# Attention output computed token-major, normalised by 32 reciprocals, and transposed by TensorE

### Which function is being tuned?

```python
q = (x @ Wq).reshape(b, n, 32, 8)                 # x is layer-normalised
k, v = jnp.split(ctx @ Wkv, 2, axis=-1)           # each b, n, 32, 8
q, k = rope(q, pos), rope(k, pos)
w = softmax(einsum('bqhd,bkhd->bhqk', q, k) * 8 ** -0.5)
attn = einsum('bhqk,bkhd->bqhd', w, v).reshape(b, n, 256)
x = x + attn @ Wout + bout
```

### What does the change do?

The probabilities (transposed) become the stationary operand of `attend` and the values the moving one, so that tokens lie on the partitions of the output. For each pair of heads the values have 18 columns: 8 for each head, block-diagonal over the two heads' keys, and two of ones that give the two sums. A tile's output has 16 x 18 columns. `normalise` takes 32 reciprocals of each token and multiplies with them broadcast over 8 columns; the result is transposed by TensorE into bank 5 and copied by ScalarE into `oT`, from which `project_out` reads as before.

```diff
-        vb = sb("vb", P, 2, 2, 2, 272)
+        vb = sb("vb", P, 2, 2, HEADS // 2, VC)         # VC = 2 * HD + 2
-        rc = sb("rc", P, DIM)
+        rc = sb("rc", P, HEADS)
+        on = sb("on", P, DIM)
...
# ScalarE
+            def oT_copy(t):
+                act.wait_ge(oT_filled, t + 1)
+                wait(act, a_filled, t)
+                a.copy(oT[:], bank[5][:, 0:DIM]).then_inc(oT_ready, 1)
...                                                      # step
-                        for gr in (g0, g0 + 1):
-                            pT_copy(s - 1, gr)
+                        pT_copy(s - 1, g0)
+                        if out and g0:
+                            oT_copy(s - 2)
+                        pT_copy(s - 1, g0 + 1)
...                                                      # behind the last pT_copy of the last tile
+            oT_copy(TILES - 2)
+            oT_copy(TILES - 1)
...
# VectorE, normalise
-                v.reciprocal(rc[:], bank[4][:, DIM:2 * DIM]).then_inc(rc_done, 1)
+                src = bank[4][:, 0:HEADS // 2 * VC].rearrange("p (q c) -> p q c", c=VC)
+                v.reciprocal(rc[:].rearrange("p (q j) -> p q j", j=2), src[:, :, 2 * HD:VC]).then_inc(rc_done, 1)
                 dve.wait_ge(rc_done, t + 1)
-                v.tensor_tensor(oT[:], bank[4][:, 0:DIM], rc[:], ALU.mult).then_inc(oT_ready, 1)
+                wait(dve, oT_filled, t)
+                v.tensor_tensor(on[:].rearrange("p (q j d) -> p q j d", j=2, d=HD),
+                                src[:, :, 0:2 * HD].rearrange("p q (j d) -> p q j d", j=2),
+                                rc[:].rearrange("p (q j) -> p q j", j=2).unsqueeze(3).broadcast_to(
+                                    [P, HEADS // 2, 2, HD]), ALU.mult).then_inc(on_ready, 1)
...
# TensorE, attend
-                for half in range(2):
+                for q in range(HEADS // 2):
+                    i = 4 * (q % 8 // 2) + 2 * (q // 8) + q % 2
                     for b in range(2):
-                        for r in range(2):
-                            for g in range(GROUPS):
-                                c = 256 * r + 32 * (half * GROUPS + g)
-                                product(half, r, g, vb[:, p, b].rearrange("p r c -> p (r c)")[:, c:c + 32],
-                                        slice(64 * b, 64 * b + 64), half * P + b * 64)
-                    for r in range(2):
-                        for g in range(GROUPS):
-                            m = product(half, r, g, hone[:, r, :], slice(0, P), DIM + half * P)
+                        rows = slice(64 * b, 64 * b + 64)
+                        m = mm(bank[4][rows, q * VC:(q + 1) * VC], pT[:, i, rows], vb[:, p, b, q, :],
+                               start=True, stop=True)
                 m.then_inc(o_filled, 1)
+            def transpose_o(t):
+                pe.wait_ge(on_ready, t + 1)
+                wait(pe, x1_ready, t)
+                for k in range(KD):
+                    m = nc.tensor.transpose(bank[5][:, k * P:(k + 1) * P], on[:, k * P:(k + 1) * P], ident[:])
+                m.then_inc(oT_filled, 1)
...                                                      # step: behind transpose_p(s - 1, 1 - p, 2)
+                if out:
+                    transpose_o(s - 2)
...                                                      # behind the last step
+            transpose_o(TILES - 2)
+            attend(TILES - 1, 1, roped=False)
             for k in range(KD):
                 project_out(TILES - 2, k)
-            attend(TILES - 1, 1, roped=False)
-            pe.wait_ge(x1_ready, TILES - 1)
             pe.wait_ge(w12_ready, 2)
             expand(0)
+            transpose_o(TILES - 1)
             pe.wait_ge(b2_ready, 1)
             pe.wait_ge(e_ready, 4)
+            transpose_xl(1, 1)
             for k in range(KD):
                 project_out(TILES - 1, k)
-            transpose_xl(1, 1)
```

More of the change, by code:

```diff
@@ L36 @@
 XC = HC + SEQ
+VC = 2 * HD + 2
 def wait(eng, sem, value):
@@ L83, in build @@
         hmask_g = sb("hmask_g", P, 16)
-        hone = sb("hone", P, 2, 32)
         xa = sb("xa", P, TILES, DIM)
@@ L186, in build @@
         rc_done = sem("rc_done")
+        on_ready = sem("on_ready")
+        oT_filled = sem("oT_filled")
         oT_ready = sem("oT_ready")
@@ L489, in v_copy @@
                     for j in range(2):
[L490 to L494, removed]
+                        src = bank[6][64 * b:64 * b + 64, 0:DIM].rearrange("p (q j d) -> p q j d", j=2, d=HD)
+                        a.copy(vb[64 * j:64 * j + 64, p, b, :, HD * j:HD * j + HD], src[:, :, j, :])\
+                            .then_inc(v_ready, 1)
             def q_copy(t):
@@ L508, in xT_high, with step @@
                 a.copy(flat(xT[0]), bank[7][:, 0:3 * P]).then_inc(xT_split, 1)
-            def step(s, p, before=True, after=True, ahead=True):
+            def oT_copy(t):
+                act.wait_ge(oT_filled, t + 1)
+                wait(act, a_filled, t)
+                a.copy(oT[:], bank[5][:, 0:DIM]).then_inc(oT_ready, 1)
+            def step(s, p, before=True, after=True, out=True, ahead=True):
                 for g0 in (0, 2):
                     if before:
-                        for gr in (g0, g0 + 1):
-                            pT_copy(s - 1, gr)
+                        pT_copy(s - 1, g0)
+                        if out and g0:
+                            oT_copy(s - 2)
+                        pT_copy(s - 1, g0 + 1)
                     for gr in (g0, g0 + 1):
@@ L522, in step @@
                     k1_copy(s + 1)
-            act.wait_ge(consts_dve, 4)
+            act.wait_ge(consts_dve, 3)
             xT_high(0)
@@ L531, in _ @@
             step(0, 0, before=False)
-            step(1, 1)
+            step(1, 1, out=False)
             with act.Fori(1, 4) as i:
@@ L605, in _ @@
             v.memset(vb[:].rearrange("p a b c d -> p (a b c d)"), 0.0).then_inc(consts_dve, 1)
[L606 to L609, removed]
-                for r in range(2):
-                    m = v.memset(hv[:, r, r, b, :], 1.0)
-                m.then_inc(consts_dve, 1)
+            dve.wait_ge(consts_dve, 1)
+            for j in range(2):
+                ones_j = vb[64 * j:64 * j + 64].rearrange("p a b c d -> p (a b c) d")[:, :, 2 * HD + j:2 * HD + j + 1]
+                v.memset(ones_j, 1.0).then_inc(consts_dve, 1)
             def moments(st, L, t0, t1, var_scale, var_bias, step, base, done):
@@ L959, in project_qk @@
                 pe.wait_ge(xT_ready, t + 1)
-                wait(pe, oT_ready, t - 2)
+                wait(pe, on_ready, t - 2)
                 for k in range(KD):
@@ L1020, in attend @@
                 else:
[L1021 to L1024, removed]
-                for half in range(2):
-                    for b in range(2):
-                        for r in range(2):
-                            for g in range(GROUPS):
-                                c = 256 * r + 32 * (half * GROUPS + g)
-                                product(half, r, g, vb[:, p, b].rearrange("p r c -> p (r c)")[:, c:c + 32],
-                                        slice(64 * b, 64 * b + 64), half * P + b * 64)
-                    for r in range(2):
-                        for g in range(GROUPS):
-                            m = product(half, r, g, hone[:, r, :], slice(0, P), DIM + half * P)
-                m.then_inc(o_filled, 1)
+                    pe.wait_ge(on_ready, t)
+                for q in range(HEADS // 2):
+                    i = 4 * (q % 8 // 2) + 2 * (q // 8) + q % 2
+                    for b in range(2):
+                        rows = slice(64 * b, 64 * b + 64)
+                        m = mm(bank[4][rows, q * VC:(q + 1) * VC], pT[:, i, rows], vb[:, p, b, q, :],
+                               start=True, stop=True)
+                m.then_inc(o_filled, 1)
+            def transpose_o(t):
[4 more added lines that the diff above has]
+                m.then_inc(oT_filled, 1)
             def project_out(t, k, b=5):
@@ L1041, in project_out @@
                     pe.wait_ge(oT_ready, t + 1)
-                    wait(pe, x1_ready, t)
                 m = mm(bank[b][:, 0:DIM], oT[:, k * P:(k + 1) * P], wo[:, k, :], start=(k == 0), stop=(k == KD - 1))
@@ L1051, in mu_sums @@
                 pe.wait_ge(x1_ready, s - 2)
+                pe.wait_ge(oT_ready, s - 1)
                 for e in range(4 * q, 4 * q + 4):
```

### Where does the old version spend its time?

One profiled execution on the slowest core, in us unless ns is written; L12 is line 12 of the kernel. 1 busy time (PEld: TensorE's weight loads), 2 busy tenths in 40 slices (PEclk: granted clock), 3 DMA queues, 4 the chain that ended last, 5 costly groups with the idle time before them and its releaser, 6 DMA issues.

```text
span 550.6 us, 14914 instructions
## 1 busy us (share of the span) xinstructions
PE 485.3 (88%) x5784; PEld 388.5 (71%) x5784; DVE 390.8 (71%) x861; ACT 305.2 (55%) x599; POOL 148.3 (27%) x248
## 2 busy tenths in 40 slices
PE   0576999989597969897999999999999999999995
PEld 0444666655365646575888888888888888888885
DVE  5788988986889897957657565756575657665653
ACT  1354565665354545560765576557655765577554
POOL 3429311336646470321131112111211121112100
PEclk9957999999697978997999999999999999999998
DMA  6500000006000200000000000000000000000000
GB/s 175 217 6 6 7 7 7 8 1 161 8 6 5 65 0 0 2 3 1 1 11 11 2 11 10 10 8 1 10 10 10 0 10 10 10 0 10 11 11 11
DMA packets 15731, 11.71 MB, mean 21 GB/s; under 512 B 7072, under 2 KB 15184, under 8 KB 15440
## 3 DMA queue, kind: packets, MB, share of 16 engines
q1 hardware_dynamic: 15696, 11.21, 6.7%
HBM read 9.11 MB, written 2.10 MB: 20 GB/s over the span
## 4 chain that ended last, share of the span: by engine, by line
PE 71%; DVE 19%; ACT 5%; issue 3%; SPq 1%; DMA 1%; POOL 0%; DVEq 0%; ACTq 0%
PE psum L944 14%; PE psum L945 12%; PE psum L946 12%; PE psum L1167 8%; PE psum L1182 6%; PE psum L994 4%; PE psum L1009 4%; DVE qkr L681 4%; PE psum L1023 4%; DVE rc L711 3%; PE psum L1043 2%; DVE mx L694 2%; DVE pb L699 2%; DVE pb L859 2%; ACT vb L494 2%
## 5 line engine op out<-in xcount | busy, mean ns | idle before, releaser
L562 ACT COPY mu_raw<-psum 128x384 f32<-128x384 f32 x96 | 41.1, 445 | 116.4 <-PE psum L1167 116.3
L837 DVE TENSOR_REDUCE es<-eb 128x4 f32<-128x512 f32 x64 | 42.9, 686 | 61.3 <-ACT eb L554 61.3
L477 ACT ACTIVATE pb<-pb 128x512 f32<-128x512 f32 x64 | 39.4, 632 | 66.5 <-DVE pb L699 66.5
L1167 PE MATMUL psum<-w_raw,eb 64*128 64x129 f32 x1024 | 68.3, 284 | 2.9 <-DVE w_raw L830 1.7
L1167 PEld LDWEIGHTS psum<-w_raw,eb 64*128 64x128 f32 x1024 | 62.2, 191 | 8.4 <-DVE pb L859 4.2
L347 POOL TENSOR_TENSOR sm<-sm,mhalf 128x1 f32<-128x1 f32 x16 | 8.8, 548 | 170.0 <-DVE sm L816 170.0
L944 PE MATMUL psum<-mun_h,xlT_l 128*128 128x512 f32 x128 | 52.2, 408 | 0.2 <-DVE xlT_l L823 0.2
L1009 PEld LDWEIGHTS psum<-ident,pb 128*128 128x128 f32 x256 | 31.9, 159 | 29.0 <-issue 24.7
L1009 PE MATMUL psum<-ident,pb 128*128 128x128 f32 x256 | 47.0, 315 | 5.9 <-ACT vb L494 3.8
L859 DVE TENSOR_TENSOR pb<-psum,rh 128x384 f32<-128x384 f32 x96 | 49.3, 513 | 3.3
L946 PE MATMUL psum<-mun_h,xlT_h 128*128 128x512 f32 x128 | 50.5, 395 | 0.0
(11 more groups left out here) (160 smaller groups left out, 1114.8 us busy)
## 6 DMA issues: line engine op xcount, KB each, us to landing
mu_raw<-in_L_ffn_mu SPq DMA_DIRECT2D x1, 2048.0 KB, 13.5
out<-w_raw SPq DMA_DIRECT2D x16, 128.0 KB, 1.7
xa<-in_x SPq DMA_DIRECT2D x1, 1536.0 KB, 9.2
ctile<-in_ctx SPq DMA_DIRECT2D x16, 64.0 KB, 1.8
w_raw<-in_L_ffn_W SPq DMA_DIRECT2D x2, 512.0 KB, 5.3
w_raw<-in_L_ffn_W SPq DMA_DIRECT2D x1, 1024.0 KB, 8.7
xa<-in_x SPq DMA_DIRECT2D x1, 512.0 KB, 3.6
mu_raw<-in_L_ffn_b SPq DMA_DIRECT2D x1, 512.0 KB, 2.9
```

The source lines that it names most:

```text
L837: v.reduce_sum(es[:, 4 * c:4 * c + 4], eb[:, 4 * c:4 * c + 4, :], AX.X).then_inc(es_ready, 1)
L1167: m = mm(bank[HB[i % 3] + b][:, n * XC:(n + 1) * XC], eb[rows, e, :], xw[rows, e, :], start=True, stop=True)
```

### How long did it take before?

| | before |
|---|---|
| median of the runs | 552.36 us |
| the profiled execution: its own time, its span | 552.89 us, 550.6 us |
| TensorE matmul busy | 485.3 us (88%) |
| VectorE busy | 390.8 us (71%) |
| ScalarE busy | 305.2 us (55%) |
| GpSimd busy | 148.3 us (27%) |
| mean granted clock of TensorE | 0.947 |
| chain that ended last | TensorE 71%, VectorE 19%, ScalarE 5%, issue 3% |

### Faster or slower?

Slower: a run takes 4.2% more time than it did.

The kernel became slower: 575.88 us (median; 574.37 to 579.57) against 552.92 us, a ratio of 1.0416 (95% interval 1.0387 to 1.0445), about 23 us.

A forecast was written before the change was run, and what follows sets the result against it. It took the 16 attention tiles to be paced by VectorE and TensorE passing work to and fro; 552.4 us, less 11 for shorter reciprocals, plus 1 in the last tile, gave 542 us, 534 to 549 in 8 of 10 cases.

The forecast's parts named there:

- The reciprocal takes 0.37 us in place of 1.75: VectorE's normalisation in each attention tile: 32 elements of a partition instead of 256, 1.4 us less per tile.
- The attention products take 1.0 to 2.0 us in place of 1.97: TensorE in each attention tile: 64 instructions instead of 96; with two added transposes of 0.38 us this about cancels.
- The copy on ScalarE fills idle time: ScalarE in each attention tile: the added copy, shorter than 0.49 us, fits into the engine's idle time.
- The way to the other side: Output projection waits for ScalarE's copy behind exponentials; products 0.9 us later in fifteen tiles, about 560 us; slower overall 0.07.
- Ten reciprocals on the chain give 14 us, of which 11 come through: Attention tiles: some ten of sixteen reciprocals lie on the chain of waits; 14 us saved, some 11 us counted on.
- In the last tile, transpose, copy and the later output projection cost about 1 us more than the reciprocal saves: End of attention: transpose, copy and the output projection of the tile before add about 1 us net.

### Why was the prediction wrong?

It forecast 542 us (534 to 549) from 552.4; measured were 575.9. The main cause of the loss: in four steps of the attention, TensorE's sums of squares of the expert keys have to wait (1.6 us in three of them, 0.4 in one) for the new copy of the attention output, which stands behind exponentials on ScalarE, and behind each of these waits TensorE's granted clock falls from 2.4 to 1.2 GHz. The four steps take 68.4 us in place of 48.6, 19.8 of the 23.9 us by which the span grew. With that copy moved ahead of the exponentials alone, the kernel took 548.0 to 557.4 us in four executions, the kernel before 549.4 to 554.8 beside it, and in its trace the clock stayed at 2.4 GHz through these steps; with a like wait put alone into the same four steps of the kernel before, that took 570.0 us in place of 552.9.

- **The reciprocal takes 0.37 us in place of 1.75.** Right: 0.35.
- **The attention products take 1.0 to 2.0 us in place of 1.97.** Right, at the upper end: 2.00 us at the full clock. At the half clock they took 3.54.
- **The copy on ScalarE fills idle time.** This is the step that failed. ScalarE has idle time, but it passes it in waiting, in order, for VectorE's subtraction ahead of two exponentials (1.92 us), and the copy stood behind them. Its length, 0.38 us, is not its price; its price is when it ends. And the change gives it a second customer, by a wait that the shortened diff does not show: the sums of squares, which share PSUM bank 5 with the transposed output and had started straight after the logits. The forecast had no wait of theirs in it.
- **The way to the other side: the output projection waits for the copy, 0.9 us later in fifteen tiles, about 560 us.** The right suspect and the wrong place. The output projection comes behind more work and waits less: in the changed kernel 4.4 us in eight waits over the whole attention, none of them between 60 and 130 us, and with three of the four sums freed of the wait 0.4 us in that stretch. It was the sums that met the copy, in four steps only; and what a wait costs there is not its own length. Where the clock fell the steps of the changed kernel came to 16 to 18 us from 12, where it didn't fall (seen once, in the changed kernel with its values widened from 18 to 32 columns by zeros) 13.5. In all, direct waits of 5.3 us stand beside a loss of 19.8 us in the four steps.
- **Ten reciprocals on the chain give 14 us, of which 11 come through.** Too high even without the wait. With the copy ahead of the exponentials TensorE does not wait for it between 60 and 130 us, and each of tiles 2 to 5 takes 11.9 us in place of 12.2; the whole span of the traced execution is 4.4 us shorter than before (546.2 against 550.6). The chain of the kernel before, from the low half of the transposed input to the projection of queries and keys:

```profile
75.69 0.56 DVE xT_l L664
76.25 1.68 DVE rc L711
77.92 0.02 issue
77.95 0.44 DVE oT L713
78.38 0.14 issue
78.52 0.36 PE psum L944
78.87 0.12 PE psum L945
```

  and the same stretch with the copy moved ahead of the exponentials:

```profile
77.81 0.57 DVE xT_l L670
78.37 0.14 issue
78.51 0.63 PE psum L1020 x4
79.14 0.59 PE psum L1005 x8
79.73 0.59 PE psum L1020 x4
80.31 0.22 PE psum L1046 x2
80.53 0.12 PE psum L955
80.65 0.12 PE psum L956
```

  To the second product of the projection it takes 78.87 - 75.69 = 3.18 us before and 80.65 - 77.81 = 2.84 then. The normalisation has left the chain altogether, but the transposes and logits that had run beside it fill its place: TensorE's own path was only 0.3 us shorter. Most of what VectorE saved it now waits for logits, as its waits between 60 and 120 us show (us in total, times, longest us), before and then with the copy moved:

```profile
DVE mx L694 <- PE psum L994: 2.1, 4, 0.6
```

```profile
DVE mx L700 <- PE psum L1005: 7.1, 10, 0.8
```

  A share of 3% on the chain of waits told how long the path was through the reciprocal, not how much shorter the next path is.
- **In the last tile, transpose, copy and the later output projection cost about 1 us more than the reciprocal saves.** Too low: from the reciprocal of tile 13 to the end the changed kernel takes 326.2 us in place of 321.2. In the trace with the copy moved ahead of the exponentials that stretch took 320.7, so the copy's place is the likely cause here too.

Of the rest of the loss, 2.5 us stand ahead of the first of the four steps, in tile 1; the kernel before with the added wait shows 2.0 of them too, ahead of its first wait, so most of them do not come from the change. Tiles 6 to 13 win 3.8 us back; the last two tiles, with a wait of 1.43 us of the output projection for the same copy and a fall of the clock behind it, lose 7.3, of which 2.2 come back by the end. These shares were read from single traces and not tested one by one.

### What carries over to other kernels?

When a copy is put on an engine with idle time, look at what stands ahead of it in that engine's order and what that waits for, and search the whole diff for every new wait on its semaphore; the price is when the copy ends, not how long it takes. On TensorE a new wait has to be priced with the clock behind it: here 1.6 us of standing still cost 3 to 6 us where the clock fell, and about 1.5 us where it did not. Before a saving on the chain of waits is counted, look for the work that runs beside it, which takes over as soon as it is gone.

### What did the runs show of the hardware?

The clock fell behind waits as short as 1.6 us, in a stretch where TensorE was otherwise busy at the full clock: behind all four in the kernel before with the added waits, behind three of four with 32 columns of values, behind the one that was left when three of the four sums were freed, and in the changed kernel behind all three of that length and once, at 93.8 us, behind a wait of only 0.40 us, soon after the clock had risen again. The first fall of the changed kernel lasted from about 73 to about 90 us, that of the kernel before with the added waits from about 73 to 79. But not every wait of that length brings a fall: in the kernel before TensorE stands still from 122.5 us for 1.7 us (L1114, eight instructions with 512 moving columns), and the granted clock stays at 1.00 (its waits from 60 to 130 us there: us in total, times, longest us; then the stretch from 120 to 132 us: length, busy us of TensorE, its weight loads, VectorE, ScalarE and GpSimd, granted clock, DMA share, GB/s):

```profile
PE psum L1114 <- DVE xT_l L664: 1.7, 1, 1.7
120.00:132.00 12.00, 9.25 (x123) 5.41 (x112) 6.14 (x12) 7.59 (x18) 3.15 (x6) 1.00 0.28 60
```

The falls counted here came behind waits of the sums, eight instructions with one moving column each; what a fall needs beside the wait was not tested. The Trainium skill's page "TensorE: Matmul & The Clock Gate", section "A second HAM failure mode: psum-queue depth-cycling", tells of short idle times between groups of products, frequent enough to let the clock go to and fro, and of throughput lost in that way; the traces with falls agree.

In the timelines the 64 attention instructions take 2.05 us at the full clock with 18 moving columns and 2.06 with 32, and the expert stage's like instructions 2.09 with 64: narrowing the moving operand gave next to nothing there, with 64 columns of weights to load for each. The 96 products of before, with 32 columns of weights each, took 1.97 us, so less for each. The Trainium skill's page "TensorE: Matmul & The Clock Gate", section "LDWEIGHTS (loading the stationary operand)", has the time of a load go by the columns of the weights, as columns divided by 1.2 in ns. An estimate from that figure, 64 loads of 53 ns or 3.4 us, is well above the 2.05 us measured at the full clock, so the figure does not fit here. That the loads set the pace is not shown: no run changed the width of the weights alone, and a fixed cost of each instruction would give equal times as well.
